# Gated delta rule: second chunk corrected by weighted key products instead of a state matrix, with level products of two chunks taken in turn

**Profiler page.** How to read it: one execution, slowest core, us unless ns; L and a number is a source line. 1 busy time by engine, 2 the same in 40 slices (tenths; PEclk the granted TensorE clock), 3 DMA queues, 4 the chain that set the end, 5 groups by cost and what they waited for, 6 DMA issues and landing times. The chain is left out here.

```text
span 1635.7 us, 32153 instructions
## 1 busy us (share of the span) xinstructions
PE 1496.5 (91%) x11146; PEld 1085.5 (66%) x11146; DVE 1160.4 (71%) x2840; ACT 872.6 (53%) x1956; POOL 344.7 (21%) x315
## 2 busy tenths in 40 slices
PE   6799999999999999999999999869779999888884
PEld 4567767767767767768677677755665777755553
DVE  3778878878878878788788788543336766575676
ACT  2665655755664755755656557152214666435552
POOL 2213213213113123132132132026102100040001
PEclk8899999999999999999999999779979999997896
DMA  3112112022021021121121120115000000000000
GB/s 125 62 27 71 33 37 71 6 64 69 4 68 55 16 71 52 19 71 45 26 71 39 31 71 7 21 44 232 1 0 1 1 2 1 1 26 1 1 2 26
DMA packets 125082, 64.17 MB, mean 39 GB/s; under 512 B 107457, under 2 KB 112577, under 8 KB 122337
## 3 DMA queue, kind: packets, MB, share of 16 engines
q1 hardware_dynamic: 90064, 60.81, 12.5%
q10 hardware_dynamic: 34960, 2.63, 1.5%
HBM read 55.93 MB, written 7.47 MB: 39 GB/s over the span
## 5 line engine op out<-in xcount | busy, mean ns | idle before, releaser
L945 DVE SCALAR_TENSOR_TENSOR d_act_t<-d_raw,d_taps,d_act_t 128x1024 f32<-128x1024 f32 x192 | 249.0, 1305 | 50.9 <-ACT d_act_t L482 46.4
L641 PE MATMUL d_ps<-x_feat,d_w 128*128 128x512 f32 x512 | 244.5, 612 | 1.0 <-DVE d_s L919 1.0
L454 POOL TENSOR_TENSOR d_sqsum<-d_sqsum,d_sqo 128x512 f32<-128x512 f32 x64 | 81.7, 1276 | 414.6 <-ACT d_sqo L607 410.1
L641 PEld LDWEIGHTS d_ps<-x_feat,d_w 128*128 128x128 f32 x512 | 91.8, 191 | 91.5 <-issue 86.9
L423 POOL TENSOR_TENSOR d_e<-d_gb,d_future 128x512 f32<-128x512 f32 x64 | 93.1, 1485 | 182.6 <-DVE d_inv L1001 143.3
L686 PE MATMUL d_ps<-d_wo,d_dl 128*128 128x256 f32 x544 | 122.1, 382 | 8.1 <-ACT d_vtok L549 6.5
L686 PEld LDWEIGHTS d_ps<-d_wo,d_dl 128*128 128x128 f32 x544 | 102.0, 190 | 34.2 <-ACT d_vtok L549 18.9
L641 PE MATMUL d_ps<-x_feat,d_wz 128*128 128x512 f32 x256 | 118.5, 596 | 0.0
L554 ACT ACTIVATE d_sz<-d_ps 128x512 f32<-128x512 f32 x64 | 38.4, 656 | 149.5 <-PE d_ps L641 149.5
L479 ACT COPY d_raw<-d_ps 128x512 f32<-128x512 f32 x128 | 74.9, 585 | 53.1 <-PE d_ps L641 50.5
L549 ACT ACTIVATE d_vtok<-d_ps,d_srk 128x128 f32<-128x128 f32 x256 | 67.9, 416 | 63.7 <-issue 62.4
(11 more groups left out here) (331 smaller groups left out, 3385.3 us busy)
## 6 DMA issues: line engine op xcount, KB each, us to landing
d_gb<-d_rows SPq DMA_DIRECT2D x16, 1024.0 KB, 6.2
d_w<-in_w SPq DMA_DIRECT2D x16, 512.0 KB, 3.4
d_wo<-in_wout SPq DMA_DIRECT2D x17, 256.0 KB, 2.7
d_wz<-in_wz SPq DMA_DIRECT2D x16, 256.0 KB, 2.8
d_blocks_u<-d_inv SPq DMA_DIRECT2D x16, 256.0 KB, 2.0
d_nblk<-d_blocks_n SPq DMA_DIRECT2D x16, 128.0 KB, 2.0
d_u<-d_blocks_u SPq DMA_DIRECT2D x128, 16.0 KB, 2.0
m_wqn<-in_m_wqn SPq DMA_DIRECT2D x1, 2048.0 KB, 10.1
```

Of the source, the lines that this page charges most:

```text
L454: pool.tensor_tensor(sqsum[:, :, c, :], sqsum[:, :, c, :], sqo[:, g, :, :], ALU.add).then_inc(sq_added, 1)
L641: last = pe.matmul(out, weights[:, k, f * P:(f + 1) * P], x.feat[:, k, half * 512:(half + 1) * 512], start=k == 0, stop=k == KT - 1)
L945: dve.scalar_tensor_tensor(acc, raw[:, f, :, k:k + S], taps[:, f * TAPS + k:f * TAPS + k + 1], acc, ALU.mult, ALU.add).then_inc(conv_step, 1)
```

**Starting point.**

| what | before |
|---|---|
| times of three runs | 1652.35 us median (1632.49 to 1657.34) |
| profiled execution | 1637.5 us, span 1635.7 us |
| TensorE busy in the span | 1496.5 us (91%) |
| VectorE, ScalarE, GpSimd busy | 1160.4, 872.6, 344.7 us |
| TensorE busy from 450 to 520 us | 68.60 of 70.00 us, clock granted 1.00 |
| TensorE waiting for `d_act_t` (L487) at L709, 60 to 1040 us | once, 6.7 us |
| TensorE waiting for `d_vtok` (L549) at L686, 60 to 1040 us | 15 times, 6.5 us in all |
| clock granted from 64 to 66 us | 0.50 |

**Computes.**

```python
q, k, v = silu(causal_conv(x @ W_qkv))       # 16 heads of q, k; 32 of v; 128 each
beta = sigmoid(b)
g = -exp(A_log) * softplus(a + dt_bias)
q, k = l2norm(repeat(q, 2)), l2norm(repeat(k, 2))

def step(state, ts):                          # 256 tokens in order
    q_t, k_t, v_t, g_t, b_t = ts
    state = state * g_t[..., None, None]      # g_t is exp(g)
    kv_mem = einsum('bhk,bhkv->bhv', k_t, state)
    delta = b_t[..., None] * (v_t - kv_mem)
    state = state + einsum('bhk,bhv->bhkv', k_t, delta)
    return state, einsum('bhk,bhkv->bhv', q_t, state)

core, then RMS norm, * (1 + norm_w) * silu(z), @ W_out
```

**Patch.** The state matrix goes. The first chunk's keys are multiplied with the second chunk's keys and queries (a third pair in `CHUNKS`), both products are weighted by `e10`, an exponential of the decay between the two tokens, and the results `n10` and `pr10` meet the first chunk's deltas directly: `n10` times `dl` is subtracted from the second chunk's values, `dl` times `pr10` is accumulated into its outputs. `k1`, `kw`, `eg`, `qg`, `s1`, `negc` and the transpose of the first chunk's keys are no longer made. `e10` takes eight activations of 128 columns in place of two of 512. On TensorE the order of the last part becomes: deltas of the first chunk, corrections, cross outputs, outputs of the first chunk, deltas and outputs of the second. At the levels 32 and 64 the solve of the second chunk and the apply of the first are issued alternately. The output projection follows the query products directly and waits for the values group by group; the second gate projection moves behind it.

```diff
+        CHUNKS = [(0, 0), (1, 1), (0, 1)]
-        KB = [0, 2]
-        KTB = 4
+        KB = [0, 2, 4]
 # GpSimd
+                pool.wait_ge(bias_done, n + 1)
+                pool.tensor_tensor(bias10[:, :, :], bias[:, :, 0, :], gb[:, :, 0, :, P - 1].rearrange("p v b -> p b v"),
+                                   ALU.add).then_inc(bias10_done, 1)
-                pool.tensor_copy(k1[:, :, :], by_batch(act_t[:, 0, :])[:, :, P:]).then_inc(k1_done, 1)
 # ScalarE
-            def row_exponents(n):
-                act.wait_ge(gb_in, n * 16 + 16)
+            def cross_exponents(n):
+                act.wait_ge(bias10_done, n + 1)
+                act.wait_ge(pr10_done, n * VPK)
                 for v in range(VPK):
-                    act.activation(eg[:, v, :, :], gb[:, v, 1, :, :], ACT.Exp).then_inc(eg_done, 1)
+                    for b in range(B):
+                        last = act.activation(e10[:, v, b, :], gb[:, v, 1, b, :], ACT.Exp, bias=bias10[:, b, v:v + 1])
+                    last.then_inc(e10_exp, 1)
...
-                for v in range(VPK):
-                    act.wait_ge(s1_mm, i * VPK + v + 1)
-                    act.copy(s1[:, v, :, :].rearrange("p b n -> p (b n)"), ps[:, DB[v], :]).then_inc(s1_done, 1)
 # TensorE, start of a head
-                for c in range(CH):
+                for j, (early, late) in enumerate(CHUNKS):
                     for b in range(B):
-                        k = act_t[:, 0, feat_cols(b, c)]
-                        mm = pe.matmul(ps[:, KB[c], b * P:(b + 1) * P], k, k, start=True, stop=True)
+                        mm = pe.matmul(ps[:, KB[j], b * P:(b + 1) * P], act_t[:, 0, feat_cols(b, early)],
+                                       act_t[:, 0, feat_cols(b, late)], start=True, stop=True)
                     mm.then_inc(kk_mm, 1)
-                for b in range(B):
-                    mm = pe.transpose(ps[:, KTB, b * P:(b + 1) * P], act_t[:, 0, feat_cols(b, 0)], ident)
-                mm.then_inc(kt_mm, 1)
...
-                for c in range(CH):
-                    pe.wait_ge(n_done, i * NG + c * VPK + VPK)
+                for j, (early, late) in enumerate(CHUNKS):
+                    if j < CH:
+                        pe.wait_ge(n_done, i * NG + j * VPK + VPK)
+                    else:
+                        pe.wait_ge(n10_done, i * VPK + VPK)
                     for b in range(B):
-                        mm = pe.matmul(ps[:, KB[c], b * P:(b + 1) * P], act_t[:, 0, feat_cols(b, c)],
-                                       act_t[:, 1, feat_cols(b, c)], start=True, stop=True)
+                        mm = pe.matmul(ps[:, KB[j], b * P:(b + 1) * P], act_t[:, 0, feat_cols(b, early)],
+                                       act_t[:, 1, feat_cols(b, late)], start=True, stop=True)
                     mm.then_inc(kq_mm, 1)
-                pe.wait_ge(kw_done, i * VPK + VPK)
-                gate(1)
-                pe.wait_ge(vt_done, i * NG + NG)
                 pe.wait_ge(wo_in, i * 16 + 16)
-                output(i)
-                for j in range(2, 2 * VPK):
-                    pe.wait_ge(pr_done, i * NG + 2 * j - 2)
+                for j in range(4):
+                    pe.wait_ge(vt_done, i * NG + VB.index(YB[j]) + 1)
+                    output(i, [j])
+                pe.wait_ge(pr10_done, i * VPK + VPK)
+                for j in range(1, 2 * VPK):
+                    if j >= 2:
+                        pe.wait_ge(pr_done, i * NG + 2 * j - 2)
                     gate(j)
 # TensorE, levels (32 shown, 64 alike)
-                solve32(1)
-                apply32(0)
+                for k in range(HU):
+                    mm = solve32(1, k)
+                    if k == HU - 1:
+                        mm.then_inc(w_mm, 1)
+                    mm = apply32(0, k)
+                mm.then_inc(x_mm, 1)
 # TensorE, end of a head
+                for v in range(VPK):
+                    pe.wait_ge(dl_done, i * NG + v + 1)
+                    pe.wait_ge(x_done, i * N_X + X_AT[2][v])
+                    for b in range(B):
+                        mm = pe.matmul(ps[:, DB[VPK + v], b * P:(b + 1) * P], n10[:, v, b, :], dl[:, v, b, :],
+                                       start=True, stop=True)
+                    mm.then_inc(r_mm, 1)
...
-                        mm = pe.matmul(ps[:, DB[g], b * P:(b + 1) * P], kw[:, g, b, :], dl[:, g, b, :],
-                                         start=True, stop=True)
-                    mm.then_inc(s1_mm, 1)
+                        pe.matmul(ps[:, OB[VPK + v], b * P:(b + 1) * P], dl[:, v, b, :], pr10[:, v, b, :],
+                                  start=b == 0, stop=False)
...
-                        mm = pe.matmul(ps[:, DB[g], b * P:(b + 1) * P], k1[:, b, :], s1[:, v, b, :],
-                                         start=True, stop=True)
-                    mm.then_inc(ks_mm, 1)
...
-                        pe.matmul(ps[:, OB[g], b * P:(b + 1) * P], dl[:, g, b, :], pr[:, g, b, :],
-                                  start=True, stop=False)
-                        mm = pe.matmul(ps[:, OB[g], b * P:(b + 1) * P], s1[:, v, b, :], qg[:, v, b, :],
-                                         start=False, stop=True)
+                        mm = pe.matmul(ps[:, OB[g], b * P:(b + 1) * P], dl[:, g, b, :], pr[:, g, b, :],
+                                       start=False, stop=b == B - 1)
 # VectorE
-                    dve.tensor_tensor(kw[:, v, :, :], banked(KTB), e[:, v, :, P - 1:P].to_broadcast([P, B, P]), ALU.mult
-                                      ).then_inc(kw_done, 1)
+                    dve.tensor_tensor(n10[:, v, :, :], e10[:, v, :, :], banked(KB[CH]), ALU.mult).then_inc(n10_done, 1)
...
+                    dve.tensor_tensor(pr10[:, v, :, :], e10[:, v, :, :], banked(KB[CH]), ALU.mult).then_inc(pr10_done, 1)
...
-                    dve.tensor_tensor(qg[:, v, :, :], eg[:, v, :, :], by_batch(act_t[:, 1, :])[:, :, P:], ALU.mult
-                                      ).then_inc(qg_done, 1)
...
-                convolve_next(9, 10)
+                convolve_next(9)
+                for v in range(VPK):
+                    dve.wait_ge(r_mm, i * VPK + v + 1)
+                    dve.tensor_tensor(vtok[:, VPK + v, :, :], vtok[:, VPK + v, :, :], banked(DB[VPK + v]), ALU.subtract
+                                      ).then_inc(r_done, 1)
+                convolve_next(10)
                 scale_output(0)
                 scale_output(1)
-                    for b in range(B):
-                        dve.scalar_tensor_tensor(vtok[:, g, b, :], ps[:, DB[g], b * P:(b + 1) * P],
-                                                 negc[:, b, v:v + 1], vtok[:, g, b, :], ALU.mult, ALU.add
-                                                 ).then_inc(r_done, 1)
```

More of the change, by code:

```diff
@@ L208, in delta_rule @@
         lnb = sb("lnb", [P, NT, NV])
-        negc_all = sb("negc_all", [P, NT, NV])
         future = sb("future", [P, P])
@@ L212, in delta_rule @@
         act_t = sb("act_t", [P, CONV_T, B * S])
-        k1 = sb("k1", [P, B, P])
         sz = sb("sz", [P, VPK, B * S])
         gb = sb("gb", [P, VPK, CH, B, P])
-        eg = sb("eg", [P, VPK, B, P])
-        soft, mag = (eg[:, v, :, :].rearrange("p b n -> p (b n)")[:, 0:2 * NT * NV].rearrange("p (a t h) -> p a t h", a=2, t=NT)
+        e10 = sb("e10", [P, VPK, B, P])
+        soft, mag = (e10[:, v, :, :].rearrange("p b n -> p (b n)")[:, 0:2 * NT * NV].rearrange("p (a t h) -> p a t h", a=2, t=NT)
                      for v in range(2))
@@ L223, in delta_rule @@
         bias = sb("bias", [P, B, CH, VPK])
-        negc = sb("negc", [P, B, VPK])
+        bias10 = sb("bias10", [P, B, VPK])
         vtok = sb("vtok", [P, NG, B, P])
@@ L242, in delta_rule @@
         dl = sb("dl", [P, NG, B, P])
-        qg = sb("qg", [P, VPK, B, P])
-        decay, cum = (qg[:, v, :, :].rearrange("p b n -> p (b n)")[:, 0:NT * NV].rearrange("p (t h) -> p t h", h=NV)
+        pr10 = sb("pr10", [P, VPK, B, P])
+        decay, cum = (pr10[:, v, :, :].rearrange("p b n -> p (b n)")[:, 0:NT * NV].rearrange("p (t h) -> p t h", h=NV)
                       for v in range(2))
[L246 to L249, removed]
+        n10 = sb("n10", [P, VPK, B, P])
+        wba = n10[:, 0, 0:KT, 0:2 * NV]
+        g_rows = sb("g_rows", [NV, CH, B, P])
         sqsum = sb("sqsum", [P, B, CH, P])
@@ L260, in delta_rule @@
             sem, ("n_out", "n_in", "u_out", "t16_in", "ubd_in", "u_in", "inv_step"))
[L261 to L264, removed]
+        ba_mm, g_act, g_dve, cum_mm, turn_mm, rows_copied = map(
+            sem, ("ba_mm", "g_act", "g_dve", "cum_mm", "turn_mm", "rows_copied"))
+        taps_picked, normw_picked, bias_picked, zeroed = map(
+            sem, ("taps_picked", "normw_picked", "bias_picked", "zeroed"))
         proj_mm, proj_copied, conv_step, silu_done = map(sem, ("proj_mm", "proj_copied", "conv_step", "silu_done"))
         z_mm, z_done = sem("z_mm"), sem("z_done")
[L267 to L271, removed]
```

(163 more changed lines are left out.)

**Estimate beforehand.** TensorE, busy almost without a break, was taken to bound each middle head. Its path was put at +1.1 us per head, 16 to 20 us in all, plus 8 us for the clock: 1678 us, range 1640 to 1715.

**After the run.** Change in run time: +2.9%.

The changed kernel took 1685.45 us (median of four runs, 1678.66 to 1688.09), the kernel before 1650.73 us (1632.49 to 1657.34). The two medians are 34.7 us or 2.1% apart; the ratio on record, taken from fast runs alone, is 1.0287, 95% interval 1.0243 to 1.0332: slower by about 2.9%. The profiled execution took 1685.95 us, its span is 1684.1 us, against 1637.5 us and 1635.7 us before.

A forecast was written before the change was run, and what follows sets the result against it.

The forecast's parts named there:

- Work on TensorE: End of a middle head: eight products (1.95 us) and a 0.39 us wait go; front grows about 0.5 us; some 1.9 us less.
- The late SiLUs: ScalarE: squares 1.5 us later, exponentials +1.3 us; TensorE waits about 3.3 us before value transposes; net +1.5 us before alternation.
- The alternation: Levels 32 and 64 on TensorE: alternating 32-wide products gives 0.3 to 0.5 us, the 64-wide ones nothing.
- The clock: Value transposes after the SiLU wait: a 3.3 us wait may bring the 1.2 GHz level in some heads; 8 us added.
- The rival: SiLUs arrive in time and TensorE keeps 2 us per head: 1620 us; no chance of its own given.

**Why the prediction was right, and which term was mis-sized.**

**The main cause.** In the changed kernel ScalarE finishes the next head's last SiLU 3.1 us after TensorE could use it, in each of the 15 heads behind the first, and behind each of these waits TensorE ran at 1.2 GHz for a while. With the wait filled by twelve useless products the kernel fell from 1685.45 to 1660.22 us; with the exponentials moved ahead of the squares, so that the wait was gone, it took 1629.7 us, less than the 1641.79 us of the kernel before on the same chip. The replaced products are not what is slow: with the wait gone, a head without a fall of the clock took 61.48 to 61.85 us, against 63.07 to 63.31 before.

**Direction and range.** The forecast was 1678 us, range 1640 to 1715, with 0.45 for "within 2%" and 0.42 for slower. The time lies in the range, on the forecast side, and the size is 2.9% where 1.7% was said. "Within 2%" had a little more chance than the outcome. That the forecast came within 8 us of 1685.45 is in part luck: its 26 us were added to 1652.35 us, the median of three executions, while its rows came from an execution of 1637.5 us. From that one the same sum gives about 1663 us, and the profiled execution of the changed kernel took 1685.95.

**Work on TensorE.** It was said that eight products (1.95 us) and a wait of 0.39 us go from the end of a head, and that its front grows. The end, from the first deltas to the next head's key products, went from 13.66 to 11.20 us, where these two terms give 11.3. Right.

**The late SiLUs.** It was said that the squares start 1.5 us later, since the first chunk's outputs now stand behind corrections and cross products, that the exponentials grow by 1.3 us, and that a wait of 3.3 us results. Measured: 1.65 us later, 1.29 us more, and 0.14 us because the two squares now run apart; the SiLUs end 3.1 us later against the first deltas (17.04 us behind them, 13.95 before), and the wait is 3.12 us. Both parts are as said. Their sum alone gives a delay of 2.8 us and a wait of 2.7; the forecast put the SiLUs 0.3 us later and TensorE 0.3 us earlier than its own terms, and that its 3.3 us lie so near 3.12 owes something to this. With the exponentials put back to two instructions (the bias of each batch left out) the wait was 1.82 us. This was the reading that carried the forecast: the chain on an engine with 38.5 us of work in a head of 63.3 us decides, because its instructions stand in one order and the first of them had moved.

**The alternation.** It was said to give 0.3 to 0.5 us at level 32 and nothing at level 64. From the first products of level 32 to those of level 64 a head at the full clock took 5.76 us, 6.23 before (480.57 to 486.80): 0.47 us. From there to the deltas it took 6.18 us (441.79 to 447.97), 6.26 before (486.80 to 493.06): 0.08 us. At level 64 the alternated products end sooner, but 0.77 us comes back as a wait for VectorE's copy, which stands behind three convolution steps. Right in both, within 0.1 us. With the levels put back in sequence the same stretches took 6.23 and 6.26 us.

**The clock: the term that was mis-sized.** The forecast had 8 us for it, for "some heads", and 16 to 20 us for the path. All 15 waits of 3.1 us brought the clock down, and a fall cost 1.72 us (the transposes 2.92 us in place of 1.96, the gate products 2.64 in place of 1.88). A head without a fall grew by only 0.9 us, if it is taken from the run with the filled wait (64.1 us between transposes on average, 63.2 before), where 1.1 was said: some 13 us over the kernel. The rest of the 50 us by which the profiled stage grew, some 37 us with the falls in the middle of seven heads, went with the low clock; this split is an estimate from the distances between heads. The forecast took the one such wait of the profile before, 6.75 us in the first head, for a sign of what might happen "in some heads"; it had no row for a wait of 3 us. In the changed kernel the clock fell behind each of the 15 waits of 3.1 us, and with the levels put back in sequence behind 13 of 15; behind waits of 1.82 us and of 0.45 us it held in all middle heads. The Trainium skill, "TensorE: Matmul & The Clock Gate", section "Why this matters for your kernels", warns against idle gaps between bursts of products because they bring the lower clock back. The traces agree, but for the two waits of 3.1 us that left the clock up.

**The rival** said that the SiLUs come in time and TensorE keeps 2 us per head, 1620 us. The run in which they do come in time took 1629.7 us, so its size was fair: 1.5 us less per head without a fall. What did not hold in the changed kernel was its condition.

**What stays open.** The clock is also low in the middle of some heads: seven in the changed kernel, six with the exponentials first, three with the wait filled, none in the profile of the kernel before. It is seen behind the small products (16, 64 and 1 columns) with TensorE busy, and putting the levels back in sequence did not remove it. No run isolates what brings it on. It is part of the 37 us above, and the run with the exponentials first shows its price by itself: 62.80 us per head on average against 61.7 without a fall. Nor is it shown that the change brings it on: the profile before is one execution of 1637.5 us, and other executions of that kernel took up to 1657.34 us. Over 19 of them the slowest was 20 us above the fastest at a lower mean clock (0.941 against 0.955), what about twelve falls of 1.7 us would cost, by estimate; no trace of such an execution was kept. It is open, too, why two of the 15 waits of 3.1 us left the clock up when the levels stood in sequence.

**What to carry to other kernels.**

When a change takes products away from the engine that bounds a stage, follow the other engines' program order from the first instruction that it moves: here ScalarE idled 7.7 us, then squared outputs that had become available later, and everything behind the squares came late, though it did not depend on them. Price a new wait on TensorE twice, once as idle time and once as products at half the clock behind it, and check whether a wait a microsecond shorter would not be followed by a fall. Here order mended it: one block moved took the kernel from 2.9% slower to 0.8% faster than the kernel before.

**What the runs showed of the hardware that was not expected.**

- Idle time of TensorE is not priced in proportion. 1.3 us less of ScalarE work per head, some 20 us in all, moved the ratio from 1.029 to 0.998, since waits of 1.82 us left the clock at 2.4 GHz and those of 3.12 us did not. It is not certain in the single case: with the levels in sequence, two waits of 3.1 us in 15 left it up.
- The kernel before has times that go with the clock as well: over the same 19 runs the fastest, 1632.52 us, had a mean granted clock of 0.955 and the slowest, 1652.8 us, one of 0.941. A comparison of a few runs of such a kernel can be off by about 1% for that alone.
- Products in opposite quadrants of the array run side by side. Timeline of TensorE, changed kernel, level 64:

```profile
443.92 0.27 PE L782 MATMUL d_ps<-d_tt,d_n 64*64 64x64 f32 x1
443.93 0.27 PE L787 MATMUL d_ps<-d_u,d_w 64*64 64x64 f32 x1
444.03 0.22 PE L782 MATMUL d_ps<-d_tt,d_n 64*64 64x64 f32 x1
444.03 0.22 PE L787 MATMUL d_ps<-d_u,d_w 64*64 64x64 f32 x1
...
445.00 1.13 PE L644 MATMUL d_ps<-d_raw,const 128*128 128x512 f32 x2
```

The solve (rows 0 to 63 into columns 64 to 127) and the apply (the other way) start within 0.01 us of each other, and 32 instructions took 1.08 us, where the same number in sequence took 2.1 us. The Trainium skill, "TensorE: Matmul & The Clock Gate", section "Part 3: Packing small matmuls — row/col tiling", states that products at different tile positions run concurrently; the trace agrees.
